# Order of weight preparation in routed blocks, and the place of two shared experts, in a four-layer graph and expert kernel

**Trace summary.** One profiled execution on the slowest core, in us unless ns is written; L12 is line 12 of the kernel. 1 busy time (PEld: TensorE's weight loads), 2 busy tenths in 40 slices (PEclk: granted clock), 3 DMA queues, 4 the chain that ended last, 5 costly groups with the idle time before them and its releaser, 6 DMA issues.

```text
span 1851.3 us, 22610 instructions
## 1 busy us (share of the span) xinstructions
PE 1449.7 (78%) x8406; PEld 1056.1 (57%) x8406; DVE 1315.3 (71%) x1881; ACT 795.6 (43%) x1356; POOL 617.5 (33%) x390
## 2 busy tenths in 40 slices
PE   2792777299798999759885878878797998389994
PEld 2572566285577888638531323333556777378883
DVE  7655667875636887576849999999655557478884
ACT  1001566106345777422366544445251112167771
POOL 8013355100103676400002666666200000237753
PEclk7695899698899999869885999999999999599997
DMA  5003456302104777511000000000130000357874
GB/s 213 1 23 105 149 190 221 111 7 71 60 27 158 244 254 245 186 44 37 1 0 0 0 1 0 1 1 0 44 145 18 1 0 24 110 187 249 257 235 141
DMA packets 72729, 174.05 MB, mean 94 GB/s; under 512 B 16898, under 2 KB 38524, under 8 KB 72108
## 3 DMA queue, kind: packets, MB, share of 16 engines
q1 hardware_dynamic: 60716, 132.24, 21.7%
q0 software_dynamic: 11904, 40.37, 6.4%
HBM read 152.71 MB, written 19.87 MB: 93 GB/s over the span
## 4 chain that ended last, share of the span: by engine, by line
PE 44%; DVE 32%; ACT 11%; issue 8%; DMA 3%; POOL 1%; ACTq 0%; SPq 0%; DVEq 0%; POOLq 0%
PE psY L811 12%; DVE work L1814 10%; PE psH L718 9%; PE psY L734 6%; PE psH L760 4%; PE psY L775 3%; ACT xn L1085 3%; PE psY L823 3%; DVE wparts L1362 3%; DVE work L1809 2%; ACT work L1068 2%; ACT wparts L1031 2%; DVE work L1482 1%; DMA xn<-zd_f 1%; DVE x L1519 1%
## 5 line engine op out<-in xcount | busy, mean ns | idle before, releaser
L718 PE MATMUL psH<-V,wparts 128*128 128x256 f16 x2160 | 259.7, 281 | 57.0 <-DVE wparts L1362 53.9
L626 POOL TENSOR_TENSOR work<-work,wparts 128x904 f32<-128x904 f32 x96 | 201.7, 2101 | 237.1 <-DVE work L1814 232.7
L718 PEld LDWEIGHTS psH<-V,wparts 128*128 128x128 f16 x2160 | 213.0, 100 | 98.7 <-DVE wparts L1362 61.5
L734 PE MATMUL psY<-wparts,work 128*128 128x256 f16 x2160 | 244.8, 273 | 2.9 <-DVE wparts L1362 2.9
L1482 DVE SCALAR_TENSOR_TENSOR work<-xn,work 128x512 f16<-128x512 f32 x180 | 140.8, 784 | 138.4 <-ACT work L1068 138.3
L734 PEld LDWEIGHTS psY<-wparts,work 128*128 128x128 f16 x2160 | 211.2, 98 | 28.6 <-DVE wparts L1362 3.7
L1085 ACT ACTIVATE xn<-psH,b 128x256 f32<-128x256 f32 x360 | 153.2, 488 | 157.3 <-PE psH L718 157.3
L944 PE MATMUL psH<-work,ident 128*128 128x452 f32 x384 | 175.5, 585 | 46.1 <-POOL work L626 31.9
L1814 DVE TENSOR_TENSOR_SCAN work<-psM,carry,work 128x452 f32<-128x452 f32 x192 | 206.6, 1134 | 0.4
L1244 ACT ACTIVATE psM<-adjT,mA 128x452 f32<-128x452 f32 x192 | 123.1, 642 | 153.6 <-DVE work L1814 153.6
L561 POOL DMA_INDIRECT V<-xd_f,gi x40 | 45.5, 1137 | 361.2 <-DVEq L1467 350.1
(11 more groups left out here) (276 smaller groups left out, 2413.7 us busy)
## 6 DMA issues: line engine op xcount, KB each, us to landing
stage<-in_w SPq DMA_DIRECT2D x102, 512.0 KB, 5.5
work<-in_w SPq DMA_DIRECT2D x36, 512.0 KB, 3.8
adjT<-in_w SPq DMA_DIRECT2D x36, 512.0 KB, 4.4
wparts<-in_w SPq DMA_DIRECT2D x18, 512.0 KB, 5.9
adjT<-in_adj SPq DMA_DIRECT2D x11, 677.0 KB, 17.2
adjT<-in_adj POOLq DMA_DIRECT2D x1, 7447.0 KB, 21.6
tmp<-in_b SPq DMA_DIRECT2D x30, 128.0 KB
b<-in_b SPq DMA_DIRECT2D x28, 128.0 KB
```

The lines of the kernel that those rows point to most:

```text
L626: nc.gpsimd.tensor_tensor(hC[k % 2][:, b, :], hS[k % 2][:, b, :], Cs[k % 4].rearrange("p (o n) -> p o n", o=1).broadcast_to([P, 2, MW]), A ...
L718: last = nc.tensor.matmul(psH[i % H_BANKS][:, f % 2 * BLK:(f % 2 + 1) * BLK], wp[fb][:, s, 0, wq, (kk * fb + f) * P:(kk * fb + f + 1) * P] ...
L734: last = nc.tensor.matmul(psY[y % Y_BANKS][:, 0:D], hB[fb][s][hq][:, f, h * P:(h + 1) * P], wp[fb][:, s, 1, wq, f * D:(f + 1) * D], start= ...
```

**Timings so far.**

| what | value |
|---|---|
| median of 3 runs | 1856.41 us (1855.7 to 1856.7) |
| profiled execution: its own time, its span | 1853.47 us, 1851.3 us |
| TensorE busy (matmuls) | 1449.7 us, 78% of the span |
| VectorE busy | 1315.3 us, 71% |
| ScalarE busy | 795.6 us, 43% |
| GpSimd busy | 617.5 us, 33% |
| low part of one weight piece, VectorE L1362 | 1215 ns, 102 times |
| first layers of routed blocks, TensorE L718 | 259.7 us |

**Computes.**

```python
x = x + _L1_gnn_ref(_layernorm(x), adj)
# _L1_ffn_ref on t = _layernorm(x): D = 256, F = 1024, 8 routed experts, 2 shared, top 2
hs = gelu(einsum('td,nfd->ntf', t, sw1) + sb1)            # both shared experts
shared = einsum('ntf,ndf->td', hs, sw2) + sb2.sum(axis=0)
probs = softmax(t @ gate_w.T + gate_b)
top_v, top_i = top_k(probs, 2)
hr = gelu(einsum('td,efd->etf', t, rw1) + rb1)
oe = einsum('etf,edf->etd', hr, rw2) + rb2
x = x + shared + einsum('etd,te->td', oe, cw)             # cw: top_v at top_i
x = x + _L2_gnn_ref(_layernorm(x), adj, ...)
```

**Modification.** Routed blocks: at the start of block k ScalarE and VectorE prepare the first matrix and the input of block k+1, and then turn to block k's GELUs and hidden splits. Second layer: d1 is cut into da (shared expert 8) before f1 and dz (shared expert 9) after it. The routing of f1 begins before da's first hidden split; the combine of f1 runs inside dz, and the layer norm is dz's tail. Buffers move accordingly: f1's wide staging, output rows and read-back rows go to xT and V, and its weight slots are swapped.

```diff
-DENSE = {"d1": 8, "f2": 4}
+DENSE = {"da": 8, "dz": 8, "f2": 4}
...
+W_SLOT = {(_s, _u): {"f1": _u + 1, "dz": 1}.get(_s, _u) % 2 for _s in FB for _u in range(UNITS[_s])}
...
 # SyncE
-            load_blocks("f1", lambda: sp.wait_ge(h_done, H0["f1"]))
+            load_blocks("f1", lambda: sp.wait_ge(idx_set, ROUTE["f1"] + 1))
+            sp.wait_ge(y_used, Y_BANKS + Y0["f1"] + HALVES * (NB - B_SLOTS + 1))
+            load_biases("dz", 0, 9)
+            for i in range(PIECES["dz"]):
+                load_piece("dz", 0, 9, i)
             load_rows("f1")
...
 # TensorE
-            dense("d1", {1: count_before, 2: invert, 5: lambda stage: turn(stage, 0)})
+            dense("da", {0: count_before, 1: invert, 2: lambda stage: turn(stage, 0)})
             blocks("f1")
+            dense("dz")
...
 # ScalarE, blocks(), for every block k
+                    if k + 1 < NB:
+                        for i in range(firsts):
+                            block_weights_hi(stage_, k + 1, i)
+                        block_input_hi(stage_, k + 1)
                     for p in range(pairs):
...
-                        if p % 2 == 0 and k + 1 < NB:
-                            block_weights_hi(stage_, k + 1, p // 2)
-                        if p == 0 and k + 1 < NB:
-                            block_input_hi(stage_, k + 1)
...
             blocks("f1", ACT.Gelu)
+            act.wait_ge(h_done, H0["f1"] + (NB - 1) * (FB["f1"] // 2))
+            first_weights_hi("dz", 0)
+            act.wait_ge(y_done, Y0["f1"] + HALVES * (NB - 1) + 1)
+            first_weights_hi("dz", 1)
+            dense("dz", ACT.Gelu, lambda s, c: None)
...
 # VectorE, blocks(), for every block k
+                    if k + 1 < NB:
+                        for i in range(half):
+                            weights_lo(stage_, k + 1, i)
+                        block_input_lo(stage_, k + 1)
                     for p in range(pairs):
                         hidden_lo(k, p)
-                        if p % 2 == 0 and k + 1 < NB:
-                            weights_lo(stage_, k + 1, p // 2)
-                        if p == 0 and k + 1 < NB:
-                            block_input_lo(stage_, k + 1)
...
-            dense("d1", 1.0, {0: lambda: route_a("f1", True), 1: lambda: route_b("f1", False), 2: lambda: route_c("f1"),
-                              5: first_block_of_f1}, None)
+            route_a("f1", True)
+            dense("da", 1.0, {0: lambda: route_b("f1", False), 1: lambda: route_c("f1"), 2: first_block_of_f1}, None)
             blocks("f1")
-            combine_and_normalise("f1")
+            for i in range(PIECES["dz"]):
+                weights_lo("dz", 0, i)
+            dense("dz", 1.0, {1: lambda: combine("f1", 0), 2: lambda: combine("f1", 1)}, normalise_x)
```

More of the change, by code:

```diff
@@ L62 @@
     ("t_f1", T_ITEMS, 0),
-    ("d1", 2 * NC * 8, 2 * NT),
+    ("da", NC * 8, NT),
     ("f1", NB * 4, NB * HALVES),
+    ("dz", NC * 8, NT),
     ("g2", 2 * T_ITEMS, 2 * NT),
@@ L89 @@
 PIECES = {k: 2 * fb * KD * P // PIECE for k, fb in FB.items()}
-BUFFERS = {"f0": 4, "d1": 2, "f1": 4, "f2": 2, "f3": 4}
-UNITS = {"f0": NB, "d1": 2, "f1": NB, "f2": 2, "f3": NB}
+BUFFERS = {"f0": 4, "da": 2, "f1": 4, "dz": 2, "f2": 2, "f3": 4}
+UNITS = {"f0": NB, "da": 1, "f1": NB, "dz": 1, "f2": 2, "f3": NB}
+KEY = {"f0": 0, "da": 1, "f1": 1, "dz": 1, "f2": 2, "f3": 3}
 Q = {}
@@ L96 @@
 ORDER = {}
-for _s in ("f0", "d1", "f1", "f2", "f3"):
+for _s in ("f0", "da", "f1", "dz", "f2", "f3"):
     _n = PIECES[_s]
@@ L133 @@
         B_LOAD[_s, _u] = (_b, _n[_b])
-X_SPLIT0 = {"d1": 0, "f2": 1}
+HALF0 = {"da": 1, "dz": 1, "f2": 0}
+X_SPLIT0 = {"da": 0, "dz": 0, "f2": 1}
+W_SLOT = {(_s, _u): {"f1": _u + 1, "dz": 1}.get(_s, _u) % 2 for _s in FB for _u in range(UNITS[_s])}
 ROUTE = {"f0": 0, "f1": 1, "f3": 2}
@@ L242, in build @@
         z0 = xT[:, 0:NT * D].rearrange("p (j n) -> p j n", j=NT)
+        z1 = {"f0": xn, "f1": V[:, 0:NT * D].rearrange("p (j n) -> p j n", j=NT), "f3": xn}
         wflat = wparts[:, :, :, :, :].rearrange("p s w q n -> p (s w q n)")
@@ L253, in build @@
                    "f3": row_buffers(V, 4) + row_buffers(work[:, 4096:5120], 4)}
-        ysb = {k: row_buffers(work[:, 5120:5632], 2) + row_buffers(wlast[:, 1024:1536] if k == "f0" else work[:, 5632:6144], 2)
-               for k in ROUTED}
+        ysb = {"f0": row_buffers(work[:, 5120:5632], 2) + row_buffers(wlast[:, 1024:1536], 2),
+               "f1": [V[:, 1024:1280], V[:, 2402:2658]] + row_buffers(xT[:, 2 * PIECE:2 * PIECE + 512], 2),
+               "f3": row_buffers(work[:, 5120:6144], 4)}
         wp = {8: wparts[:, :, :, :, :],
               4: wflat[:, 0:8 * PIECE].rearrange("p (s w q n) -> p s w q n", s=2, w=2, q=2)}
-        wide_stage = {"f0": wflat[:, 8 * PIECE:12 * PIECE].bitcast(F32), "f1": work[:, 8192:8192 + 2 * PIECE],
+        wide_stage = {"f0": wflat[:, 8 * PIECE:12 * PIECE].bitcast(F32), "f1": xT[:, 0:2 * PIECE],
                       "f3": adjT[:, 0:2 * PIECE]}
@@ L442, in load_biases @@
                 s, _ = B_LOAD[stage_, u]
-                k, fb = stage_[1], FB[stage_]
+                k, fb = KEY[stage_], FB[stage_]
                 sp.dma_start(b1[:, s, 0:fb], a[f"b1_{k}"][bass.ds(e, 1)].rearrange("a p f -> (a p) f")).then_inc(b_in[s], DMA)
@@ L449, in load_piece @@
                 b, _, taken = STAGED[q]
-                w = a[f"w{1 + i // (n // 2)}_{stage_[1]}"][bass.ds(e, 1)].rearrange("a p f -> (a p) f")
+                w = a[f"w{1 + i // (n // 2)}_{KEY[stage_]}"][bass.ds(e, 1)].rearrange("a p f -> (a p) f")
                 o_ = i % (n // 2) * PIECE
@@ L486, in load_rows @@
                     t = slice(GROUPS[g][0], GROUPS[g][-1] + 1)
-                    for r, dst in ((0, z0), (1, xn)):
+                    for r, dst in ((0, z0), (1, z1[stage_])):
                         rows_ = zd[stage_][r * TOKENS:(r + 1) * TOKENS, :].rearrange("(t p) d -> p t d", p=P)
@@ L495, in _ @@
             sp.wait_ge(y_used, Y_BANKS + Y0["g1"])
-            load_biases("d1", 0, 8)
-            load_biases("d1", 1, 9)
+            load_biases("da", 0, 8)
             for i in range(2):
-                load_piece("d1", 0, 8, i)
+                load_piece("da", 0, 8, i)
             store_rows("f1", V3)
[L501 to L504, removed]
-            load_blocks("f1", lambda: sp.wait_ge(h_done, H0["f1"]))
+            for i in range(2, PIECES["da"]):
+                load_piece("da", 0, 8, i)
+            load_blocks("f1", lambda: sp.wait_ge(idx_set, ROUTE["f1"] + 1))
[3 more added lines that the diff above has]
+                load_piece("dz", 0, 9, i)
             load_rows("f1")
@@ L576, in last_weights @@
                     pool.wait_ge(y_done, Y0[stage_] + HALVES * (k - 1) + 1)
-                elif stage_ == "f1":
-                    pool.wait_ge(y_done, Y0["d1"] + NT * (k + 1) + 1)
+                elif stage_ == "f1" and k == 1:
+                    pool.wait_ge(y_done, Y0["da"] + NT + 1)
                 pool.wait_ge(st_in[b], loads * DMA)
-                nc.gpsimd.tensor_scalar(wp[fb][:, k % 2, 1, 0, PIECE:2 * PIECE], staged(stage_, b), WS, None, ALU.mult)\
+                nc.gpsimd.tensor_scalar(wp[fb][:, W_SLOT[stage_, k], 1, 0, PIECE:2 * PIECE], staged(stage_, b), WS, None, ALU.mult)\
                     .then_inc(w_hi["pool"], 1)
@@ L590, in blocks @@
                 if stage_ == "f1":
-                    pool.wait_ge(y_done, Y0["d1"] + 2 * NT + 1)
+                    pool.wait_ge(y_done, Y0["da"] + NT + 1)
                 gather(stage_, 2)
@@ L708, in first_layer @@
             def first_layer(stage, k):
-                fb, s = FB[stage], k % 2
+                fb, s, ws = FB[stage], k % 2, W_SLOT[stage, k]
                 pe.wait_ge(w_split, Q[stage, k, PIECES[stage] // 2 - 1] + 1)
@@ L718, in first_layer @@
                                 last = nc.tensor.matmul(psH[i % H_BANKS][:, f % 2 * BLK:(f % 2 + 1) * BLK],
-                                                        wp[fb][:, s, 0, wq, (kk * fb + f) * P:(kk * fb + f + 1) * P],
+                                                        wp[fb][:, ws, 0, wq, (kk * fb + f) * P:(kk * fb + f + 1) * P],
                                                         xb[s][xq][:, kk * BLK:(kk + 1) * BLK],
@@ L734, in second_layer @@
                             last = nc.tensor.matmul(psY[y % Y_BANKS][:, 0:D], hB[fb][s][hq][:, f, h * P:(h + 1) * P],
-                                                    wp[fb][:, s, 1, wq, f * D:(f + 1) * D],
+                                                    wp[fb][:, ws, 1, wq, f * D:(f + 1) * D],
                                                     start=(f == hq == wq == 0), stop=(f == fb - 1 and hq == 1))
@@ L751, in dense @@
                 h0, y0 = H0[stage], Y0[stage]
+                half = HALF0[stage]
                 def hidden(s, c):
@@ L760, in hidden @@
                                 last = nc.tensor.matmul(psH[(h0 + i) % H_BANKS][:, 0:CHUNK_W[c]],
```

(78 more changed lines are left out.)

**Estimate beforehand.** Prediction: TensorE idles for weight splits in f0, for almost 38 us at f1's end, and routing must be hidden before f1. Gains 20 + 4 + 4 + 26 + 2 = 56 us give 1800 us, range 1782 to 1822.

**Outcome.** Change in run time: -2.4%.

The changed kernel takes 1811.45 us (median of 4 runs, 1809.96 to 1812.51), against 1856.06 us before (4 runs). The ratio is 0.9759, with a 95% interval from 0.9742 to 0.9776: faster by 44.6 us. The profiled execution took 1809.96 us, with a span of 1807.9 us, 43.4 us less than before.

What follows compares the result with a forecast made beforehand.

Steps and rivals of the forecast that it cites:

- f0, forecast 20 us: In f0, preparing the next block's first matrix and input ahead of the GELUs gains 20 us, its start included.
- The step of the prediction that failed: In f0 blocks, next weights and input need only transposes TensorE has finished; about 1.3 us a block gained, not 1.83.
- f1 and f3, forecast 4 us each: In f1 and f3, the same reordering gains 4 us each, from first-layer waits of 8.3 and 8.1 us.
- 2 us in front of f1: Before f1, one expert has to hide routing, which now begins before the first split: gain 2 us.
- 26 us behind it: After f1, one shared expert covers scatter and read-back in a 38 us gap, leaving about 4 and 8 us: gain 26.
- The way to a slower kernel that the prediction named: Hidden splits delayed 1 us in each of 54 blocks, exposed routing adding 20 us, against 26 gained: about 1904 us; slower 0.04.

**Why the time fell by 45 us and not by 56.**

The main cause of the gain is idle time of TensorE, 401.6 us of the span before and 359.1 after, taken away in two independent ways. With the new order in the routed blocks alone the kernel took 0.986 of the time before; with the shared experts on both sides of the routed blocks alone it took 0.9906; the product, 0.9767, agrees with the measured 0.9759 (0.9742 to 0.9776). Direction and range were right: 1811.45 us lies between 1782 and 1822, 11 us above the forecast of 1800.

- **f0, forecast 20 us, measured 16.3 us.** The step of the prediction that failed is that a block would lose about 1.3 of its 1.83 us of idle time, because weights for the next block need only work that TensorE has finished. They also need their DMA. The load queue works in order and stood before the biases of a block until an output four blocks older had freed their slot; the weights were issued behind them. The old order asked for these weights only after the first GELU and met no such wait; the new one asks for them ahead of the GELUs, so ScalarE waited 30.5 us for them in f0. A block in the later half went from 7.67 to 7.25 us only. Of the 16.3 us, 9.0 came ahead of the fifth block, the first one whose biases have to wait for a slot. With the biases fetched one block later, and nothing else changed, nine gaps in a row between blocks fell to 5.68 or 5.69 us, f0 from 165.8 to 152.8 us, and the kernel to 1796.05 us, a ratio of 0.9679. So neither traffic was the limit nor the engines' own work, for which the prediction had kept only 1.3 of the 1.83 us. That 16.3 came near 20 is in part luck: idle time fell by 11.8 us, and 4.5 us are shorter matmul time at a higher granted clock, which the prediction did not count on and which other executions of the same f0 code had less of.
- **f1 and f3, forecast 4 us each, measured 3.6 and 7.1 us.** The mechanism was right, and f3's term was too small. With the order alone f1 was 204.75 us long and f3 231.2 us, as in the changed kernel; with the experts moved alone they stayed at 208.7 and 238.4 us. In f3 the waits of first layers for weight splits, 8.1 us before, are gone; one wait of 2.5 us for ScalarE stands in their place.
- **The shared experts, forecast 2 us in front of f1 and 26 us behind it.** The dense stage before f1 went from 130.1 to 67.7 us, 62.4 us less; the gap from f1's last matmul to g2's first projection grew from 38.3 to 73.3 us, 35.0 us more. Together 27.4 us of gain, where 28 was forecast. Routing was ready 44 us after the dense stage began instead of 68, since it now starts ahead of the first hidden split; the one expert left there, 67.7 us, hid it.
- **A term that the sum lacked: 6.8 us lost in g2.** The fetch of g2's weights waited for the outputs of the stage before g2. That stage is now dz, so the fetch, 8.2 us long, lay behind all of dz and held VectorE, and the stretch from g2's first projection to a fixed point in its attention went from 34.1 to 40.9 us. Fetched inside dz instead, it was 34.1 us again, and the whole stretch from f1's last matmul to that point 7.8 us shorter, though for the whole kernel (a ratio of 0.9736, 0.9718 to 0.9753) the gain is not clear of the noise. Fetched earlier still, at f1's end, it delayed dz's own weights by 4.9 us and nothing was gained (0.9758).

The measured terms make 16.3 + 3.6 + 7.1 + 27.4 - 6.8 = 47.6 us; the span fell by 43.4 us, and the rest are small differences in stages that were not changed. The way to a slower kernel that the prediction named was hidden splits on VectorE that are delayed until second layers wait. Second layers did wait, 12.7 us in f0 (2.0 before), 4.9 us in f1 and 0.9 us in f3; the trace puts these waits down to the split of their own matrix, which VectorE does behind the hidden splits.

**What to carry to other kernels.**

When work is moved ahead in an in-order engine, its inputs move ahead too: look how early each of them is issued, and what stands before it in the same load queue, for a small load that waits for a buffer can hold back the large ones behind it. When a stage is put between two others, look up every wait that is written as "all of the stage before": it now means the new stage. And a prefetch has a place that is too early as well as one that is too late.

**What the runs showed that was not expected.**

- One fetch of 1 MB (g2's weights, issued 0.8 us after the first of two weight pieces of 512 KB each) made the second of these pieces reach its reader 4.9 us later than without the fetch.
- Four profiled executions of the changed f0 code were 165.8, 166.5, 168.0 and 169.9 us long. TensorE's idle time in them was nearly the same (56.6, 56.6, 55.4 and 56.6 us); its matmul time was not (109.2, 109.9, 112.7 and 113.3 us), at mean granted clocks of 0.89, 0.89, 0.87 and 0.87. Behind the same wait of 2.56 us the second layer of f0's first block took 2.79 us in the first of these executions and 4.37 us in the last, so a difference of 4 us between two profiled executions of f0 need not come from the code.
- With the biases fetched one block later, nine gaps in a row between f0's blocks were 5.68 or 5.69 us; with the biases in their old place they were 6.7 to 8.0 us in the later half of the changed kernel's f0.
